# First graph pass: the messages of steps 12 to 15 of each chunk made by GpSimd in one multiply

### What is the reference?

```python
score = einsum('ehd,ehd->eh', K[src], Q[dst]) / sqrt(HD) + edge_bias
m = segment_max(score, dst)
ex = exp(score - m[dst])
denom = segment_sum(ex, dst)
attn = ex / denom[dst]
out = segment_sum(attn[:, :, None] * V[src], dst)
```

### What was edited?

GpSimd makes the messages of the last four steps of each chunk in one multiply, placed between two of its gathers; VectorE no longer makes them. TensorE waits for a semaphore of GpSimd's before it sums step 12, and ScalarE also waits for it before it overwrites a chunk's weights. The order of everything else is kept.

```diff
--- before.py
+++ after.py
@@ -361,14 +361,14 @@
             m.sem(k) for k in ("off", "rs", "score", "turned", "runs", "row", "v", "carry", "less"))
         s_ends, s_drop, s_grown, s_small, s_shrink, s_prob_t, s_prob = (
             m.sem(k) for k in ("ends", "drop", "grown", "small", "shrink", "prob_t", "prob"))
-        s_weights, s_msg, s_den, s_agg, s_add = (m.sem(k) for k in ("weights", "msg", "den", "agg", "add"))
+        s_weights, s_msg, s_pool_msg, s_den, s_agg, s_add = (m.sem(k) for k in ("weights", "msg", "pool_msg", "den", "agg", "add"))
         s_feat, s_rows = ([m.sem(f"{k}{i}") for i in range(2)] for k in ("feat", "rows"))
         landed = m.sems_of_pool("row", groups)
         block = m.block()
         by_head = lambda t: t.rearrange("p (h u) -> p h u", h=H)
         flat = lambda t: t.rearrange("p h u -> p (h u)")
         queries = qa[:, 1:BLOCKS + 1, 0:D]
-        V_OPS, LOADS, SET_OPS = 7, 11, 4
+        V_OPS, LOADS, SET_OPS, PAIRS_DVE = 7, 11, 4, (CH - QU) // 2
 
         @block.sync
         def _(sp):
@@ -399,7 +399,23 @@
 
         @block.gpsimd
         def _(pool):
-            for step in range(count * CH):
+            def last_messages(b):
+
+                k = b * quarters + quarters - 1
+                pool.wait_ge(landed[k % groups], (k // groups + 1) * (16 * QU))
+                pool.wait_ge(s_weights, b + 1)
+                pool.wait_ge(s_agg, (k - 1) * QU)
+                first = k * QU % RING1
+                nc.gpsimd.tensor_tensor(msg[:, 1].rearrange("p u (h c) -> p u h c", c=HC)[:, :, :, 0:HD],
+                                        ring[:, first:first + QU, D:2 * D].rearrange("p u (h d) -> p u h d", h=H),
+                                        prob[:, b % 2].rearrange("p h u -> p u h")[:, CH - QU:CH, :].unsqueeze(3)
+                                        .to_broadcast([P, QU, H, HD]), ALU.mult).then_inc(s_pool_msg, 1)
+
+            for step in range(count * CH + RING1):
+                if step >= RING1 and (step - RING1) % CH == CH // 2:
+                    last_messages((step - RING1) // CH)
+                if step >= count * CH:
+                    continue
                 if step == CH:
                     pool.wait_ge(s_q, 2)
                 if step == CH * 3 // 2:
@@ -443,8 +459,10 @@
                     if u % QU == 0:
                         pe.wait_ge(s_rs, b * quarters + q + 1)
                         pe.wait_ge(s_den, b * quarters + q + 1)
-                    if u % 2 == 0:
-                        pe.wait_ge(s_msg, i // 2 + 1)
+                    if u == CH - QU:
+                        pe.wait_ge(s_pool_msg, b + 1)
+                    elif u % 2 == 0 and u < CH - QU:
+                        pe.wait_ge(s_msg, b * PAIRS_DVE + u // 2 + 1)
                     if i >= SUM_BANKS:
                         pe.wait_ge(s_add, i - SUM_BANKS + 1)
                     nc.tensor.matmul(ps_agg[i % SUM_BANKS][:, 0:AGG], sel[:, q % 2, u % QU, :], msg[:, q % 2, u % QU, :],
@@ -591,7 +609,8 @@
             def weights_of(a):
                 act.wait_ge(s_prob, a + 1)
                 if a >= 2:
-                    act.wait_ge(s_msg, (a - 1) * CH // 2)
+                    act.wait_ge(s_msg, (a - 1) * PAIRS_DVE)
+                    act.wait_ge(s_pool_msg, a - 1)
                 nc.scalar.activation(prob[:, a % 2].rearrange("p h u -> p (h u)"), prob_e, ACT.Copy).then_inc(s_weights, 1)
 
             for s in range(2):
@@ -819,11 +838,9 @@
                 of(b, add, at, 9)
                 of(c, product, 6)
                 of(b, add, at, 10)
-                of(b, messages, 6)
                 of(b, add, at, 11)
                 of(c, product, 7)
                 of(b, add, at, 12)
-                of(b, messages, 7)
                 of(b, add, at, 13)
                 of(c, dot, 3)
                 of(b, add, at, 14, 15)
```

### What did one profiled run look like?

How to read it: one execution, slowest core, us unless ns; L and a number is a source line. 1 busy time by engine, 2 the same in 40 slices (tenths; PEclk the granted TensorE clock), 3 DMA queues, 4 the chain that set the end, 5 groups by cost and what they waited for, 6 DMA issues and landing times. The chain is left out here.

```text
span 5169.0 us, 70478 instructions
## 1 busy us (share of the span) xinstructions
PE 3960.2 (77%) x16281; PEld 2833.6 (55%) x16282; DVE 3151.2 (61%) x7783; ACT 1867.1 (36%) x5097; POOL 2287.2 (44%) x2337
## 2 busy tenths in 40 slices
PE   6977777777777659985965777777775349999998
PEld 4555555555555438874843444444443336777776
DVE  3389999999999775663034777777777771111111
ACT  1334444444444203321313555555553303333332
POOL 2265555555555010000135777777774402233332
PEclk8989999999999769996965877777776569999999
DMA  2565555555555122221155444444442441111121
GB/s 76 183 182 160 160 161 163 161 160 162 160 161 160 46 92 85 91 77 32 35 161 149 110 111 111 111 110 110 109 110 83 134 154 31 30 31 32 30 32 27
DMA packets 316117, 553.54 MB, mean 107 GB/s; under 512 B 63430, under 2 KB 213782, under 8 KB 315856
## 3 DMA queue, kind: packets, MB, share of 16 engines
q0 software_dynamic: 137120, 388.63, 28.7%
q1 hardware_dynamic: 178736, 161.98, 10.3%
HBM read 459.75 MB, written 90.62 MB: 106 GB/s over the span
## 5 line engine op out<-in xcount | busy, mean ns | idle before, releaser
L411 POOL DMA_INDIRECT attend_ring<-kv_rows,all_step_src x880 | 867.2, 985 | 595.0 <-PE attend_ps_agg L450 440.7
L914 POOL DMA_INDIRECT edge_ring<-head_rows,all_step_src x880 | 862.4, 980 | 284.0 <-issue 177.6
L950 PE MATMUL edge_ps_agg<-edge_msg,edge_sel 128*128 128x264 f32 x1760 | 650.7, 497 | 197.0 <-DVE graph_acc L1249 100.4
L450 PE MATMUL attend_ps_agg<-attend_msg,attend_sel 128*128 128x264 f32 x1760 | 592.5, 442 | 240.2 <-DVE graph_qa L766 139.1
L2765 DVE TENSOR_TENSOR moe_gl<-moe_ps_h,moe_act 128x341 f32<-128x341 f32 x210 | 107.8, 513 | 776.5 <-PE moe_ps_h L2683 776.5
L950 PEld LDWEIGHTS edge_ps_agg<-edge_msg,edge_sel 128*128 128x128 f32 x1760 | 381.2, 241 | 339.7 <-issue 155.3
L450 PEld LDWEIGHTS attend_ps_agg<-attend_msg,attend_sel 128*128 128x128 f32 x1760 | 318.5, 205 | 415.1 <-DVE graph_qa L766 182.6
L436 PE MATMUL attend_ps_q<-graph_qa,attend_sel_t 128*128 x1760 | 513.0, 419 | 5.3 <-DVE attend_prod L661 5.0
L2683 PE MATMUL moe_ps_h<-experts_w,moe_xt 128*128 x1680 | 501.3, 451 | 0.6 <-ACT moe_xt L2714 0.6
L766 DVE SCALAR_TENSOR_TENSOR graph_qa<-graph_qa,all_step_same,attend_ps_agg 128x264 f32 x880 | 422.2, 480 | 58.7 <-PE attend_ps_agg L450 42.3
L571 ACT ACTIVATE attend_sel<-all_lane,all_step_dst 128x128 f32<-128x128 f32 x880 | 281.1, 390 | 429.9 <-PE attend_ps_agg L450 406.4
(11 more groups left out here) (424 smaller groups left out, 6446.5 us busy)
## 6 DMA issues: line engine op xcount, KB each, us to landing
attend_ring<-kv_rows,all_step_src POOLq DMA_INDIRECT x880, 3.7
edge_ring<-head_rows,all_step_src POOLq DMA_INDIRECT x880
kv_rows<-qkv_kv SPq DMA_DIRECT2D x25, 512.0 KB, 2.9
experts_w<-in_w_t SPq DMA_DIRECT2D x16, 682.0 KB
attend_mask<-run_starts SPq DMA_DIRECT2D x440, 8.1 KB
edge_mask<-run_starts SPq DMA_DIRECT2D x440, 8.1 KB
head_rows<-hds_hh SPq DMA_DIRECT2D x25, 264.0 KB, 3.3
qkv_x<-in_x SPq DMA_DIRECT2D x25, 256.0 KB
```

The lines of the kernel that those rows point to most:

```text
L411: nc.gpsimd.indirect_dma_start(ring[:, step % RING1, :], None, g.kv_rows, bass.IndirectOffsetOnAxis(g.step_src[:, step:step + 1], 0)).then ...
L450: nc.tensor.matmul(ps_agg[i % SUM_BANKS][:, 0:AGG], sel[:, q % 2, u % QU, :], msg[:, q % 2, u % QU, :], start=True, stop=True).then_inc(s_ ...
L914: nc.gpsimd.indirect_dma_start(ring[:, n % slots, u, :], None, g.head_rows, bass.IndirectOffsetOnAxis(g.step_src[:, step:step + 1], 0)).th ...
L950: nc.tensor.matmul(ps_agg[i % BANKS][:, 0:AGG], sel[:, q % 2, u % QU, :], msg[:, q % 2, u % QU, :], start=True, stop=True).then_inc(s_agg, 1)
```

### How fast was the old version?

| | before |
|---|---|
| time, median of 3 runs | 5171.75 us (5171.12 to 5177.5) |
| the profiled execution's time | 5170.75 us |
| its span | 5169.0 us |
| TensorE matmul busy | 3960.2 us (77%) |
| VectorE busy | 3151.2 us (61%) |
| GpSimd busy | 2287.2 us (44%) |
| ScalarE busy | 1867.1 us (36%) |

### What happened to the run time?

The kernel needs nearly the same time, 0.48% more.

The changed kernel takes 5197.45 us (median of 8 runs, 5192.31 to 5203.51); the kernel before took 5171.43 us beside it (8 runs, 5169.17 to 5180.27). The ratio is 1.0048, with a 95% interval of 1.0037 to 1.0059: slower by half a per cent, 26 us, where about 40 us less was forecast.

A forecast was written before the change was run, and what follows sets the result against it. VectorE was taken to set most of the pace, in lockstep with TensorE through the two sum banks. A gain of 0.8 us x 55 chunks = 44 us, less a little for the clock, gave 5131 us, range 5112 to 5155.

The forecast's parts named there:

- it costs nothing: GpSimd's added multiply, 2.1 to 2.3 us, starts after the gather ending at 1024.4, done near 1027, wanted at 1028.3.
- the two engines slowing one another: GpSimd's multiply takes over 5 us, step 12 waits 0.8 us longer, near 5215 us; slower by over 0.2%: chance 0.07.
- What VectorE gains: Two of eight multiplies leave VectorE per chunk; sums of steps 12 and 13 start 0.8 us earlier, 44 us over 55 chunks.
- "a little" for the clock: Small unstated deduction from the 44 us gain, as TensorE's granted clock may fall when its idle time shrinks.
- The delay of GpSimd's gathers: Gathers come 2.5 us later per chunk, taken up by the next chunk's start; they waited 8 us a chunk for TensorE.

### Why was the prediction wrong?

**Main cause.** VectorE's multiply for the messages of steps 10 and 11 took 1.88 us in place of 0.69, in nearly every chunk, because it started 0.64 us after GpSimd's new multiply and stood still until that had ended. VectorE was the busiest engine of the pass (274.94 of 300 us before), and the message stands in front of its next adds, so the 1.2 us are on the path. They are more than the two removed messages bring. The sum of a chunk, from the two traces: 1.20 us more for the held message, 0.54 less from the add of step 9 to the chunk's end, 0.15 less ahead of that message; together 0.51 us more, times 52 chunks 26.5 us, and 26 were measured. The 0.15 are not work saved but TensorE's clock: before, 10 of 52 chunks had two stretches at the lower clock ahead of that message, after the change none had. With one wait added, so that GpSimd multiplies only after VectorE's last message, the kernel took 5162.76 us, 35 less than the change and 9 less than before; where a chunk had one stretch at the lower clock, it took 25.73 us there and 27.12 in the change. With the multiply alone added to the kernel before, on a tile of its own, the message took 1.82 us and the kernel 5287.87 us, with TensorE at its lower clock for 23.4% of the pass, which is part of that rise.

**The step that failed.** The forecast said that GpSimd's multiply starts at 1024.4, is done near 1027 and is wanted at 1028.3, so that it costs nothing. These were about right: it took 1.97 us (2.1 to 2.3 had been estimated), and TensorE waited for it once in the pass. What failed is the step from there to "it costs nothing". VectorE's row for the message of steps 10 and 11 lies inside that very time, in the trace of the kernel before:

```profile
1025.03 0.68 DVE L753 TENSOR_TENSOR attend_msg<-attend_ring,attend_prob 128x512 f32<-128x512 f32 x1
```

It reads two operands from SBUF (the V rows and the weights) while GpSimd reads SBUF as well. The forecast did name the two engines slowing one another as the way to a slower kernel, but only as a longer multiply on GpSimd's side. It was VectorE that waited: in the trace of the change 51 messages were held for 1.88 us or more, and GpSimd had started first each time; in the two cases the other way round the multiply was the longer one (2.25 and 2.36 us). The forecast's price for that way, 5215 us, lies nearer to the 5197 measured than its 5131, but by chance: its path was TensorE waiting for GpSimd in every chunk at step 12, and TensorE waited so once.

**What VectorE gains.** The forecast had 0.8 us a chunk, 44 us in all. With two messages left out and nothing put in their place, the end of the chunk, from the add of step 9 on, was 0.78 us shorter in the mean, but the kernel only 16 us faster. This term was mis-sized. At an equal clock the end of the chunk went from 7.24 to 6.68 us, so the removal is worth 0.56 us a chunk, 29 us in all; that the mean came out at the forecast's 0.8 is partly luck, as nine chunks of before, and none after the removal, had the lower clock over this part. The chunk from which the forecast read its 0.8 us is one of the nine: this part, from the add of step 9 to the next chunk's score instruction, takes 8.67 us in it:

```profile
1026.76 0.48 DVE L766 SCALAR_TENSOR_TENSOR graph_qa<-graph_qa,all_step_same,attend_ps_agg 128x264 f32 x1
...
1035.43 0.38 DVE L674 SCALAR_TENSOR_TENSOR attend_score<-attend_dots,all_step_bias 128x128 f32<-128x128 f32 x1 [0.25 <-issue]
```

And 0.64 us came back in the chunk's first part, from its start to the message of steps 10 and 11, where TensorE had the lower of its two clock levels (1.2 and not 2.4 GHz) more often (18.2% of the pass in all, before 15.4%); with equally many stretches at the lower clock that part took the same time as before, within 0.2 us. The forecast took off "a little" for the clock, about 3 us, where it took 12 us (by the medians) to 21 us (by the profiled executions). With the multiply moved out of the messages' way the kernel took 5162.76 us, still above the forecast range. The clock is not the cause of the slowdown, though: it was at the lower level for 15.2% of the pass after the change and 15.4% before, and in its one chunk without any time at the lower level the change took 25.93 us against 25.32. What makes the clock fall more often when VectorE has less to do stays open.

**What was right.** The delay of GpSimd's gathers is free. With two fills of together 2.3 us at the multiply's place, put into the kernel before, the kernel took 5169.51 us beside 5171.51.

### What carries over to other kernels?

Before work goes from VectorE to GpSimd, look at which VectorE instructions with two SBUF inputs lie in the time in which GpSimd is to read SBUF, and not only at whether GpSimd has time and delivers in time. In this kernel such work could be placed beside VectorE instructions with one operand in PSUM, or beside reductions, which kept their times: one more wait on GpSimd's side was worth 35 us. Where two engines pace each other and TensorE's clock varies, a gain read off one stretch can come back in another, so compare chunks, or parts of them, at an equal granted clock.

### What did the runs show of the hardware?

A VectorE multiply of 128x512 with both inputs in SBUF that starts during a GpSimd multiply ends 0.55 to 0.56 us after it, with shared tiles (54 cases) and without (51); it shows in the profile as a longer instruction (1.8 to 2.2 us where it starts in the multiply's first third) and not as idle time. If VectorE started first by 0.14 to 0.26 us, GpSimd's multiply took 2.25 to 2.36 us in place of 1.97 (two cases); in one case VectorE started first by 0.61 us and was held all the same, for 3.08 us. Products with one operand in PSUM (0.67 to 0.69 us), adds from PSUM (0.49), and a reduction of 1024 elements (1.21) ran beside the multiply at their usual times. Beside GpSimd's fills of 1200 elements, which read nothing, the message took 0.68 us.

Cutting 1.2 us of VectorE's work out of a chunk of 26.8 raised the part of the pass that TensorE spent at the lower of its two clock levels (1.2 and not 2.4 GHz) from 15.4% to 18.2%, and that took back 12 to 21 us of the 28 us that the cut is worth when the clock falls as often as before. One stretch at the lower clock ahead of the message of steps 10 and 11 made that part of the chunk 1.0 to 1.2 us longer, a second one 1.7 to 1.9 us more.
